# Rounding the keys on ScalarE instead of VectorE in the last batch of a cross-attention

**Profiler page.** One profiled execution on the slowest core, in us unless ns is written; L12 is line 12 of the kernel. 1 busy time (PEld: TensorE's weight loads), 2 busy tenths in 40 slices (PEclk: granted clock), 3 DMA queues, 4 the chain that ended last, 5 costly groups with the idle time before them and its releaser, 6 DMA issues. The chain is left out here.

```text
span 2364.0 us, 37285 instructions
## 1 busy us (share of the span) xinstructions
PE 2278.3 (96%) x12921; PEld 1985.5 (84%) x12921; DVE 1345.2 (57%) x2111; ACT 1036.3 (44%) x1737; POOL 1109.5 (47%) x456
## 2 busy tenths in 40 slices
PE   8999999999999999999999999999998897899996
PEld 7688889898888888898888888898876686888885
DVE  3155655565655656565656556565667546766652
ACT  3154444444444444444444444444445321545443
POOL 2155555454555555555554555554556202533334
PEclk9999999999999999999999999999999998999998
DMA  4212111121111121111111111121140102856643
GB/s 145 96 53 56 47 48 45 49 63 50 48 47 48 47 59 58 48 45 49 58 55 47 47 48 45 53 66 48 45 132 19 39 25 107 244 179 194 189 149 83
DMA packets 141464, 175.61 MB, mean 74 GB/s; under 512 B 81600, under 2 KB 105024, under 8 KB 141248
## 3 DMA queue, kind: packets, MB, share of 16 engines
q1 hardware_dynamic: 132352, 147.37, 20.7%
q10 hardware_dynamic: 4608, 16.78, 2.2%
q0 software_dynamic: 4288, 8.67, 1.8%
HBM read 135.12 MB, written 37.65 MB: 73 GB/s over the span
## 5 line engine op out<-in xcount | busy, mean ns | idle before, releaser
L504 POOL TENSOR_TENSOR k_parts<-k_t,k_parts 64x1602 fp32r<-64x1602 f32 x128 | 436.8, 3412 | 720.1 <-DVE k_parts L588 720.1
L960 PE MATMUL ps_kv<-ctx_hi,wk_hi 128*128 128x384 f32 (+1 forms) x1024 | 376.0, 367 | 9.3 <-DVE ctx_lo L785 9.3
L652 DVE TENSOR_TENSOR probs_t<-ps_pt,probs_t 128x512 fp32r<-128x512 f32 x376 | 207.7, 553 | 277.3 <-ACT probs_t L830 275.9
L960 PE MATMUL ps_kv<-ctx_hi,wk_lo 128*128 128x384 f32 (+1 forms) x1024 | 352.7, 344 | 0.0
L960 PE MATMUL ps_kv<-ctx_lo,wk_hi 128*128 128x384 f32 (+1 forms) x1024 | 352.7, 344 | 0.0
L960 PE MATMUL ps_kv<-wv_hi,ctx_hi 128*128 128x512 f32 (+1 forms) x832 | 342.8, 412 | 0.6 <-DVE wv_lo L755 0.6
L960 PE MATMUL ps_kv<-wv_lo,ctx_hi 128*128 128x512 f32 (+1 forms) x832 | 330.5, 397 | 0.0
L960 PE MATMUL ps_kv<-wv_hi,ctx_lo 128*128 128x512 f32 (+1 forms) x832 | 326.3, 392 | 0.0
L838 ACT ACTIVATE probs_both<-ps_s,neg_max 128x1601 f32<-128x1601 f32 x128 | 205.1, 1602 | 178.9 <-DVE neg_max L638 178.9
L818 ACT ACTIVATE k_t<-ps_kv,bk_sb 128x384 f32<-128x384 f32 (+1 forms) x256 | 152.5, 596 | 294.8 <-PE ps_kv L960 294.8
L493 POOL TENSOR_TENSOR ctx_lo<-ctx_raw,ctx_hi 128x1536 fp32r<-128x1536 f32 (+1 forms) x64 | 233.7, 3651 | 86.0 <-DVE ctx_hi L577 84.6
(11 more groups left out here) (315 smaller groups left out, 4079.3 us busy)
## 6 DMA issues: line engine op xcount, KB each, us to landing
ctx_raw<-ctx_dram SPq DMA_DIRECT2D x49, 768.0 KB, 4.7
w_raw<-w_dram SPq DMA_DIRECT2D x64, 512.0 KB, 4.5
rows_in<-zeros SPq DMA_DIRECT2D x150, 128.0 KB, 4.1
w_raw<-w_dram ACTq DMA_DIRECT2D x32, 512.0 KB, 4.5
ctx_raw<-ctx_dram SPq DMA_DIRECT2D x16, 900.0 KB, 4.9
q_blocks<-q_parts SPq DMA_DIRECT2D x256, 32.0 KB, 2.4
rows<-rows_in SPq DMA_DIRECT2D x8, 768.0 KB, 4.7
q_parts<-probs_t SPq DMA_DIRECT2D x16, 256.0 KB, 2.0
```

The source lines that it names most:

```text
L504: nc.gpsimd.tensor_tensor(k_parts[64 - 64 * s:128 - 64 * s, :], k_t[par][64 * s:64 * s + 64, g, :], k_parts[64 * s:64 * s + 64, :].bitcast ...
L652: nc.vector.tensor_tensor(probs_t[0:m, j:j + k, 1, :], ps_turned[kv][g][0:m, 0:k, :], probs_t[0:m, j:j + k, 0, :].bitcast(F32), ALU.subtra ...
L960: last = nc.tensor.matmul(o, still, moving, start=(k == 0 and i == 0), stop=(k == DT - 1 and i == 2))
```

**Timings so far.**

| what | value |
| --- | --- |
| time before, median of 3 runs | 2366.27 us (2365.36 to 2366.97) |
| the profiled execution: its time, its span | 2365.71 us, 2364.0 us |
| mean granted TensorE clock of the span | 0.985 of full speed |
| busy: PE, PEld, DVE, ACT, POOL | 96%, 84%, 57%, 44%, 47% |
| rounding of keys, L588 on DVE, 1640 to 1960 us | 15 times, median 992 ns |
| rest of keys, L504 on POOL, same stretch | 15 times, median 3025 ns |
| PE busy in 1780 to 1800, 1800 to 1820, 1820 to 1840 us | 17.01, 18.03, 11.33 of 20 us |

**Computes.**

```
def _L0_xattn_ref(query, context, Wq, bq, Wkv, bkv, Wout, bout):
    q = query @ Wq + bq                     # H, D = 16, 32
    kv = (context @ Wkv + bkv).reshape(B, LC, H, D, 2)
    k, v = heads of kv[..., 0] and kv[..., 1]
    scores = jnp.einsum('bhid,bhjd->bhij', q, k) * SCALE
    attn = jax.nn.softmax(scores, axis=-1)
    out = jnp.einsum('bhij,bhjd->bhid', attn, v)
    return out @ Wout + bout

x = x + _L0_xattn_ref(_layernorm(x), ctx_1024, ...)
x = x + _L0_attn_ref(_layernorm(x), ...)
x = x + _L0_ffn_ref(_layernorm(x), ...)
```

**Modification.** In the last batch alone, the rounding of the keys of pairs 2 to 7 is taken out of VectorE's sequence, where it stood ahead of the row maximum of the next pair, and put into ScalarE's, behind the rounding of the values and ahead of the first two rounded groups. The operation, its operands and its semaphore are the same. Batches 0 to 14, which also round the keys of pairs 0 and 1 of the last batch, keep it on VectorE.

```diff
@@ last_batch of VectorE
                         divide_into_tile(b)
-                    if p + 2 < PAIRS:
-                        split_k(b, par, p + 2)
                     if p + 1 < PAIRS:
                         guard(n + 1, p + 1)
@@ last_batch of ScalarE
+                def round_k(p):
+                    s, g = p % 2, p // 2
+                    act.wait_ge(scores_done, PAIRS * b + p)
+                    nc.scalar.copy(k_parts[64 * s:64 * s + 64, :], k_t[par][64 * s:64 * s + 64, g, :]).then_inc(k_hi_done, 1)
+
                 for p in range(PAIRS):
                     n = PAIRS * b + p
                     round_v(b, par, p)
+                    if p + 2 < PAIRS:
+                        round_k(p + 2)
                     copy_group(n, 0, False)
                     copy_group(n, 1, False)
```

**Outcome.** Run time went up by 0.61%.

| | before | after |
| --- | --- | --- |
| time, median | 2365.36 us (2362.43 to 2366.97, 5 runs) | 2379.34 us (2376.28 to 2380.82, 5 runs) |
| ratio to before | 1 | 1.0061, 95% interval 1.0049 to 1.0072 |
| span of the profiled execution | 2364.0 us | 2378.2 us |
| busy DVE, ACT, POOL over the span | 1345.2, 1036.3, 1109.5 us | 1338.8, 1045.3, 1108.4 us |

A forecast was written before the change was run, and what follows sets the result against it. The last batch's loop of value product, values' rounding, GpSimd's rest and next product sets the pace. Losses 6.6 + 3 + 2.3 - 0.5 = 11.4 us plus 2.6 for slow products give 14 us: 2380 us, range 2373 to 2386.

The forecast's parts named there:

- ScalarE's cast: Keys' rounding moved to ScalarE in the last batch: 1.54 us for 1602 columns, estimated from casts of 832 and 2048 columns.
- Pairs 3 and 4: Last batch: value product to next product takes 10.2 to 10.3 us instead of 6.9, losing about 3.3 us each.
- GpSimd had no slack in these pairs: Before the change, GpSimd ends the rest of the values at 1804.20 us, just ahead of the product at 1804.32.
- Pair 1: Last batch: bias sum comes about 3 us later and moves the second projection, which waits for its rows: 3 us lost.
- the slow matmuls: Last batch, TensorE: two or three new idle gaps make following products slower, about 1 us each, 2.6 us together.
- Pair 2: Last batch: this pair already waited for a late bias sum and loses about 2.3 us.
- Pair 0: Last batch: VectorE's freed 0.99 us starts the row maximum sooner and gives back about 0.5 us.
- The way to the other side: Six pairs: VectorE's row maximum, 0.99 us earlier, sets the pace; gain up to 6 us, to 2360; faster: chance 0.03.

**Why the prediction of 2380 us was right.**

The measured 2379.34 us is 0.7 us from it. The mechanism that carries the loss was right. Several terms were mis-sized, one came to nothing, and they made up for each other.

A pair is counted here from the start of one rounding of the values on ScalarE to the start of the next, in the profiles of before and after. The value product is TensorE's multiplication by the values at a pair's end.

**The main cause.** In each pair of the last batch GpSimd works through the rest of the keys, in pairs 1 to 4 a bias sum, and the rest of the values, in this order. A value product releases ScalarE's rounding of the values, and the next product needs GpSimd's rest of them. Before, VectorE rounded the keys ahead of this loop, so that GpSimd worked on them while TensorE still ran; after, GpSimd starts on them 2.45 us behind the start of the rounding of the values (pair 4; before, 0.79 us ahead of it). In pairs 3 and 4 the next product then waits for the rest of the values. In pairs 1 and 2 the late bias sum holds up VectorE's addition of the projected rows, and with it the second projection (pair 1) or the next product (pair 2). Late rounding on VectorE, with ScalarE as before, took 2383.32 us (1.0072 of before); early rounding on ScalarE took 2366.66 us (1.0005); an extra ScalarE cast of the same size and place, with the keys still early, took 2365.59 us (0.9999). So it is neither the engine nor ScalarE's time, but the place of the cast behind the wait for the value product.

**ScalarE's cast, forecast 1.54 us from two other casts, took 1.52 to 1.53 us in all six places.** The Trainium skill (ScalarE: Activation LUTs, What ACT_TABLE_LOAD costs) gives 186 ns + 0.833 ns per column for an ACTIVATE with immediate operands; an estimate from that page is 1.52 us for 1602 columns, and the trace of this cast agrees.

**Pairs 3 and 4, forecast 3.3 us each: measured 3.81 and 4.34 us.** The forecast added up 0.90 + 1.54 + 0.1 + 7.6 us from the rounding of the values to the next product, wrote 10.2 to 10.3 us for it (the terms give 10.14) and took off the 6.9 us of before. In pair 4 this time rose from 6.93 to 10.15 us, 3.2 us; the other 1.1 us are the product and the turns behind it, which ran slow. In pair 3 it rose from 6.96 to 10.79 us, 3.8 us: GpSimd's keys took 3.57 us there, not the 3.02 us read from pair 4. They took as long before (3.59 us), but early, and GpSimd's last work of that pair ended 0.8 us ahead of the product (1794.78 against 1795.57 us). That GpSimd had no slack in these pairs held for pair 4 (0.12 us) and not for pair 3.

**Pair 1, forecast 3 us, without the slow matmuls: measured 5.57 us with them. This was the step that missed by most.** VectorE's addition of the first projected rows, ahead of the second projection, was released by the first projection before and by the bias sum after; the rows are of before, then of after:

```profile
1766.61 2.36 POOL L536 TENSOR_TENSOR x<-x,bout_sb 128x1024 f32<-128x1024 f32 x1 [0.17 <-POOL k_parts L504]
1769.26 0.69 DVE L695 TENSOR_TENSOR x<-ps_kv,x 128x512 f32<-128x512 f32 x1 [1.62 <-PE ps_kv L1040]
```
```profile
1767.76 2.34 POOL L536 TENSOR_TENSOR x<-x,bout_sb 128x1024 f32<-128x1024 f32 x1 [0.17 <-POOL k_parts L504]
1770.20 0.69 DVE L695 TENSOR_TENSOR x<-ps_kv,x 128x512 f32<-128x512 f32 x1 [3.82 <-POOL x L536]
```

The second projection starts 9.04 us behind the rounding of the values (1762.00 us) instead of 5.15 us (1764.95 us), so 3.9 us later, not 3. GpSimd had begun this pair's keys 1.54 us ahead of that rounding before, and begins them 2.58 us behind it after: 4.1 us later, of which only 0.3 us had been slack, the time from the end of the bias sum to VectorE's addition. The forecast shows no working for its 3 us, so how it came to be too small stays open. And the projection itself, behind 4.22 us of idle TensorE, took 5.37 instead of 3.67 us, 1.7 us, where about 1 us had been set for each gap. With the bias sum ahead of the keys in pairs 1 and 2 both were gone, and the kernel took 2370.83 us.

**Pair 2, forecast 2.3 us: measured 1.65 us.** The next product starts 2.7 us later, but before it had itself been slow (3.14 us) and was less so after (2.12 us); the forecast left that out.

**Pair 0, forecast a gain of 0.5 us by the earlier row maximum: the step gave nothing.** The exponential did begin 0.9 us sooner (3.27 against 4.17 us behind the rounding of the values), but the next scores then waited 1.37 us for GpSimd's keys, and the time to the next product is 7.88 us against 7.92. The pair is 0.4 us shorter (10.43 against 10.82 us) because that product took 2.51 instead of 2.87 us. Two other kernels with the same work in pair 0 took 10.72 and 11.44 us for it, so 0.4 us is no more than profiles differ by.

**The slow matmuls, forecast 2.6 us in all.** They cost 1.7 us in pair 1, 1.1 us in pair 4, 0.4 us in pair 5, whose first turns ran slow, and 0.4 us in pair 7, where the granted clock of the first 3 us was 0.55 instead of 0.69; less 1.0 us in pair 2 and 0.4 us in pair 0: 2.2 us. The clock is in the windows of after (columns: window, length, busy time and count of PE, PEld, DVE, ACT, POOL, then the granted clock, DMA share, GB/s):

```profile
1771.00:1777.00 6.00, 5.96 (x13) 2.89 (x14) 2.31 (x6) 0.00 (x0) 1.12 (x1) 0.72 0.00 0
```
```profile
1813.00:1815.60 2.60, 0.00 (x0) 0.01 (x1) 1.74 (x2) 0.00 (x0) 2.44 (x2) 1.00 0.00 0
1815.60:1819.50 3.90, 3.88 (x20) 3.90 (x21) 0.86 (x3) 0.91 (x2) 0.00 (x0) 0.56 0.01 4
```

In the last window the granted clock is 0.56, so nearly all of it at the lower level, 1.2 GHz, after 2.9 us in which TensorE had nothing to do. The Trainium skill (TensorE: Matmul & The Clock Gate, Part 1) names two states, 1.2 GHz for an idle array and 2.4 GHz for a busy one; these rows agree. The cost of one such gap isn't fixed: with the bias sum ahead of the keys in pairs 1 and 2 alone, the product of pair 3 took 2.08 us behind 2.89 us of idle TensorE, and that of pair 4, which again came 10.14 us behind the rounding of the values, took 1.77 us instead of 2.91 us, behind 2.54 us.

**The way to the other side, that the earlier row maximum would set the pace and gain up to 6 us, did not come.** Pairs 1 to 5 are longer, none shorter, and even with the keys early on ScalarE, where VectorE is relieved and GpSimd is on time, the kernel took 2366.66 us and gained nothing.

**The sum.** From the first rounding of the values in the last batch to the last value product it is 15.8 us more. Of this 13.6 us are later starts of the second projection (pair 1) and of the products (pairs 2 to 4), where the forecast had 11.4, and 2.2 us slow matmuls, where it had 2.6. So the forecast of 14 us was 1.8 us short of the last batch. The whole kernel lost 14.0 us by its medians; in the two profiles, whose spans differ by 14.2 us, the last batch also began 2.6 us earlier after the change, though nothing ahead of it differs, and where it begins moves by 2.8 us from profile to profile. So that the forecast came within 0.7 us is luck; that the loss is near 14 us is not.

**What to carry to other kernels.**

When a piece of work moves into another engine's sequence, its length counts less than which wait it comes to stand behind: write down the loop that carries the pace, and see whether the new place is inside it. Work that feeds the same third engine as the loop does (here keys and values on GpSimd) costs its whole length there once it is released with the loop, though nothing of it was on the loop before. What helped here was to give the third engine in its wait what it can already do: with the bias sums of two pairs done in that wait, the loss against the kernel before was 6.3 us instead of 14.0.

**What the runs showed of the hardware.**

GpSimd's subtraction of the keys, always 64x1602, takes a time that goes with the pair whose keys it reads: 3.01 to 3.04 us for pairs 2, 3, 6 and 7, 3.56 to 3.66 us for pairs 4 and 5, 4.24 to 4.33 us for pair 0 and 3.63 to 3.67 us for pair 1, in all 16 batches of all seven profiles. On the kernel before, the keys of pairs 4, 5, 6 and 7 of batch 13 and of pairs 0 and 1 of batch 14:

```profile
1572.88 3.65 POOL L504 TENSOR_TENSOR k_parts<-k_t,k_parts 64x1602 fp32r<-64x1602 f32 x1 [6.34 <-DVE k_parts L588]
1587.43 3.64 POOL L504 TENSOR_TENSOR k_parts<-k_t,k_parts 64x1602 fp32r<-64x1602 f32 x1 [4.34 <-DVE k_parts L588]
1598.94 3.02 POOL L504 TENSOR_TENSOR k_parts<-k_t,k_parts 64x1602 fp32r<-64x1602 f32 x1 [5.75 <-DVE k_parts L588]
1613.49 3.02 POOL L504 TENSOR_TENSOR k_parts<-k_t,k_parts 64x1602 fp32r<-64x1602 f32 x1 [4.25 <-DVE k_parts L588]
1627.50 4.30 POOL L504 TENSOR_TENSOR k_parts<-k_t,k_parts 64x1602 fp32r<-64x1602 f32 x1 [8.87 <-DVE k_parts L588]
1640.98 3.65 POOL L504 TENSOR_TENSOR k_parts<-k_t,k_parts 64x1602 fp32r<-64x1602 f32 x1 [3.53 <-DVE k_parts L588]
```

The kernels shift what runs beside it in the last batch, and the times stay; so they seem to go with the slice of `k_t` that is read. What of the slice makes it slower was not tried.

The lower clock did not come behind each gap. In the changed kernel the product of pair 3 behind 2.87 us of idle TensorE took 1.76 us at a granted clock of 1.00, as the window around it shows, and that of pair 4 behind 2.89 us took 2.91 us, in a window at 0.56:

```profile
1803.60:1806.00 2.40, 2.33 (x20) 2.36 (x21) 0.49 (x2) 0.53 (x1) 0.00 (x0) 1.00 0.00 0
```

In the kernel before, a gap of 2.36 us was followed by a product of 3.14 us. An estimate of such a cost from one row, as the forecast made, can be off by all of it for a single gap.
